# Edge stage: weighting number s moved from step s + 1 to step s of the round, on ScalarE alone

### What is the reference?

```python
qi = q[dst]; kj = k[src]; vj = v[src]
alpha = jnp.sum(qi * kj, axis=-1) / jnp.sqrt(jnp.float32(D))
m = jax.ops.segment_max(alpha, dst, num_segments=n)
ex = jnp.exp(alpha - m[dst])
denom = jax.ops.segment_sum(ex, dst, num_segments=n)
a = ex / (denom[dst] + 1e-16)
out = jax.ops.segment_sum(a[..., None] * vj, dst, num_segments=n)
```

### Which lines change?

Only the order of ACT's program in a round changes. Weighting s of chunk k - 1 stands in step s (before: in step s + 1, so that number 7 stood in the next round). The copy of the exponentials stands ahead of weighting 0 in step 0. So the order in a round was: weighting 7 of the older chunk, kept exponentials, marks, weighting 0, turned marks, weightings 1 to 6, exponential. It is now: kept exponentials, weighting 0, marks, weighting 1, turned marks, weightings 2 to 7, exponential. No operation is added or taken away, and the waits inside each helper are the same.

```diff
             def body(k):
                 nxt, prv = k.plus(1), k.plus(-1)
                 for s in range(SPC):
-                    if prv.step(s - 1):
-                        weight(*prv.step(s - 1))
+                    if s == 0 and prv.within(0, NCH):
+                        softmax_kept(prv)
+                    if prv.step(s):
+                        weight(*prv.step(s))
                     if s == SPC - 1 and k.within(0, NCH):
                         softmax_exp(k)
-                    if s == 0 and prv.within(0, NCH):
-                        softmax_kept(prv)
                     if k.within(0, NCH):
                         softmax_stage(k, s)
```

### What did one profiled run look like?

How to read it: one execution, slowest core, us unless ns; L and a number is a source line. 1 busy time by engine, 2 the same in 40 slices (tenths; PEclk the granted TensorE clock), 3 DMA queues, 4 the chain that set the end, 5 groups by cost and what they waited for, 6 DMA issues and landing times. The chain is left out here.

```text
span 2708.6 us, 50916 instructions
## 1 busy us (share of the span) xinstructions
PE 2151.3 (79%) x8980; PEld 1464.7 (54%) x8981; DVE 2083.8 (77%) x6467; ACT 1315.7 (49%) x4776; POOL 1422.3 (53%) x1563
## 2 busy tenths in 40 slices
PE   6999956877778778777777778748999998388880
PEld 3444533555455555555545555537888887266660
DVE  5766435999999999999999999946888887344446
ACT  1222200777677776677666767743434443122220
POOL 2333105766666666666666666413767777244440
PEclk9999976999999999999999999979999999699995
DMA  3333106776666666666666667433222222233338
GB/s 113 120 117 118 46 24 184 234 202 192 202 201 198 187 195 200 199 189 196 196 197 194 192 196 206 120 107 102 67 69 69 66 77 60 64 92 96 99 88 291
DMA packets 196244, 390.09 MB, mean 144 GB/s; under 512 B 41501, under 2 KB 113453, under 8 KB 196065
## 3 DMA queue, kind: packets, MB, share of 16 engines
q0 software_dynamic: 97024, 259.51, 34.0%
q1 hardware_dynamic: 91026, 121.99, 13.8%
q10 hardware_dynamic: 8015, 6.92, 0.8%
HBM read 326.99 MB, written 61.11 MB: 143 GB/s over the span
## 5 line engine op out<-in xcount | busy, mean ns | idle before, releaser
L888 POOL DMA_INDIRECT e_kv<-kv_rows,e_idx x880 | 860.6, 978 | 504.0 <-ACT e_wv L1070 229.4
L1070 ACT ACTIVATE e_wv<-e_kv,e_ex 128x65 f32<-128x65 f32 x3520 | 871.9, 337 | 125.8 <-PE e_pa L1133 122.3
L1123 PE MATMUL e_pq<-slots,e_ohT 125*128 x1760 | 506.1, 413 | 68.5 <-DVE e_ohT L920 52.2
L1133 PE MATMUL e_pa<-e_wv,e_oh 128*125 128x260 f32 x1760 | 504.6, 410 | 14.1 <-ACT e_wv L1070 5.7
L1123 PEld LDWEIGHTS e_pq<-slots,e_ohT 125*128 125x128 f32 x1760 | 321.9, 198 | 220.6 <-issue 184.8
L932 DVE TENSOR_TENSOR e_prod<-e_pq,e_kv 128x512 f32<-128x512 f32 x440 | 297.9, 677 | 70.9 <-issue 51.1
L1133 PEld LDWEIGHTS e_pa<-e_wv,e_oh 128*125 128x125 f32 x1760 | 303.0, 192 | 77.8 <-ACT e_wv L1070 13.6
L938 DVE TENSOR_REDUCE e_score<-e_prod 128x8 f32<-128x512 f32 x440 | 297.2, 676 | 5.4 <-issue 3.9
L1832 POOL DMA_INDIRECT expert_rows<-m_y,m_dest x108 | 127.5, 1181 | 191.1 <-DVE m_y L1914 183.9
L953 DVE SCALAR_TENSOR_TENSOR slots<-slots,e_keep,e_pa 125x260 f32 x440 | 208.8, 475 | 15.0 <-PE e_pa L1133 8.6
L1686 PE MATMUL d_pffn<-d_W,d_fT 128*125 128x256 f32 x800 | 187.7, 383 | 0.0
(11 more groups left out here) (292 smaller groups left out, 3326.0 us busy)
## 6 DMA issues: line engine op xcount, KB each, us to landing
e_rb<-step_rows SPq DMA_DIRECT2D x55, 512.0 KB, 5.3
e_kv<-kv_rows,e_idx POOLq DMA_INDIRECT x880, 3.8
m_tk<-token_rows SPq DMA_DIRECT2D x108, 126.0 KB
kv_rows<-n_kv SPq DMA_DIRECT2D x50, 252.0 KB
f_ya<-expert_rows SPq DMA_DIRECT2D x25, 448.0 KB
n_xt<-in_x_dram SPq DMA_DIRECT2D x25, 250.0 KB
skip_rows<-n_s SPq DMA_DIRECT2D x50, 125.0 KB
mixq_rows<-n_qm SPq DMA_DIRECT2D x50, 125.0 KB
```

The costliest lines, as they stand in the source:

```text
L888: pool.indirect_dma_start(out=kv[:, k.ring, s, j, :], out_offset=None, in_=kv_d[:, :], in_offset=bass.IndirectOffsetOnAxis(ap=idx[:, k.rin ...
L1070: m = act.activation(w4[:, j, h, :], kv[:, k.ring, s, j, D + h * VH:D + (h + 1) * VH], ACT.Copy, scale=ex[:, k.ring, h, 2 * s + j:2 * s + ...
L1123: m = pe.matmul(pq[s % 2][0:EP, j * D:(j + 1) * D], ohT[:, s % OR, j, :], c.slots[:, ds(n + 1, 1), 0:D].rearrange("p a d -> p (a d)"), sta ...
L1133: m = pe.matmul(pa[s % 2][0:P, 0:SLOT], oh[:, s % OR, j, :], wv[:, k.place(s), j, :], start=j == 0, stop=j == 1)
```

### How fast was the old version?

| what | value |
|---|---|
| time, median of 3 runs | 2711.15 us (2709.65 to 2719.89) |
| the profiled execution: its time | 2710.32 us |
| its span in the profile | 2708.6 us |
| DVE busy over the span | 2083.8 us (77%) |
| PE busy over the span | 2151.3 us (79%) |
| ACT busy over the span | 1315.7 us (49%) |
| POOL busy over the span | 1422.3 us (53%) |
| weighting activations (`e_wv`) | 3520, 871.9 us busy, 337 ns each |

### What happened to the run time?

About level: a run takes 0.23% more time than it did.

With the change the kernel takes 2720.99 us (median of 18 runs, 2714.30 to 2725.72), against 2715.15 us for the kernel before, timed 18 times as well (2708.71 to 2719.89). The ratio is 1.0023, with a 95% interval of 1.0014 to 1.0032: a loss of 4 to 9 us. Single runs scatter by more than that, so the two profiled executions (2725.72 us and 2710.32 us, spans of 2724.0 and 2708.6 us) must not be subtracted as they are. Inside them the edge stage can be taken by itself: from the first masked score to the last it lasts 1307.7 us after and 1300.3 us before, so 7.3 us of the difference arose there.

The account below looks back on a forecast made before the run. The prediction took VectorE to bound the edge rounds, busy 1073.96 of 1150 us. Its terms summed to 0 us on VectorE's path, so it expected no change: 2710 us, range 2702 to 2718 us.

Parts of the forecast that it names:

- 0 us on VectorE's path: Edge rounds: ScalarE's results move by a few us, no work is added, and VectorE's path changes by 0 us.
- the term put at 0: VectorE's 14 pauses, 47.4 us over 1150 us, once a turn of its loop: ScalarE's order does not touch them.
- yet gathered rows lie for most of a round before they are read: Weighting 7 ends 2 us sooner, so its gather can start sooner; counted as 0 us on VectorE's path.
- a possible gain: Gathers that start sooner may shorten some of VectorE's pauses; a smaller gain, no size given.
- VectorE is the limit: Edge rounds: VectorE busy 1073.96 of 1150 us; fewer than 29 us remain where it could be fed sooner.
- the prediction had 0.3 us: Marks behind weighting 0: TensorE's turn of the scores starts near 1202.9 in place of 1202.56, 0.3 us later.
- the prediction had 1.3 us: Turned marks end near 1205.5, VectorE's scan reads them at 1206.83: 1.3 us of slack remain.
- Weighting 7 runs right up to the exponential: Round's end: weighting 7 may hold the exponential some 0.2 us; TensorE turned its result over 2 us after it was there.
- The rival named: Turn of the scores 0.3 us late in each of 55 rounds: about 17 us, 2728 us; slower by over 0.5%: 0.09.

### Why was the prediction wrong?

The prediction was no change, 2710 us with a range of 2702 to 2718 us. The kernel took 2720.99 us against 2715.15 us, 1.0023 of the time before (1.0014 to 1.0032): a small loss, but a clear one, and within the 0.5% to which the prediction gave a chance of 0.83. That the time itself fell outside the range is in part bad luck: the kernel before came out 4 us higher over 18 runs than over the 3 runs that the range was built on (and at 2711.88 us over 34 runs in a later series), which counts for about as much as the loss of 5.8 us.

**The main cause.** The change moves weighting 7, the last of the eight steps in which ScalarE scales a chunk's gathered value rows, from the head of the next round to the end of its own. GpSimd may gather new rows into a step's buffer as soon as that step has been weighted, so step 7's gather is released about 2 us sooner. That brings its transfers to the start of a pause of VectorE: it is issued 1.3 us ahead of the pause, and before the change 0.9 us into it. VectorE, which sets the pace of the edge rounds, stands still once in three rounds, at the turn of its loop, ahead of a product that no other engine holds up. In each of the 15 pauses the trace has exactly one packet of the DMA queue that carries instructions, and the product that ends the pause follows 2.13 to 2.17 us after that packet's start in the mean of every kernel traced; VectorE seems to wait for its next instructions. With the change the packet starts 1.50 us into the pause in place of 1.24 us, with 203 gather packets in flight in place of 130, and the 15 pauses grow from 50.8 to 55.1 us. With weighting 7 alone moved they were 55.0 us and the time 1.0030 of before; with the whole change and only that gather held back they were 49.4 us and the time 1.0001 (0.9989 to 1.0013). That last run shows that the loss comes through the gather and not through ScalarE's order as such. That the pause is an instruction fetch is not shown by a run of its own; it is read from the packet. The Trainium skill, Runtime: NRT & Kernel Launch, section Instruction fetch mechanics, says that a taken branch to a target outside the current window forces a DMA fetch of the page before execution goes on; the trace agrees, with its one instruction packet in every pause, though it does not name the packet's engine.

**The step that failed.** The prediction added up 0 us on VectorE's path. It saw the pauses and set them aside: "they fall once a turn of its loop, and ScalarE's order does not touch them." Their number was not touched, their length was: the term put at 0 measured 4.3 us. ScalarE's order sets when gathers are released, and gathers in flight delay the packet that the pause waits for. Of the gather it said that it could start sooner, "yet gathered rows lie for most of a round before they are read"; that asks only when its data are needed, and not what else its transfer stands in the way of. The thought that gathers bear on VectorE's pauses did appear, but only as a possible gain. That gain exists: with weightings 0 to 6 alone moved the pauses were 46.7 us, 4.1 us shorter.

**What held.** VectorE is the limit: outside the pauses its idle time over 1150 us was 28.4 us, before 28.6 us. The chain that finds the segment maximum, which goes back and forth between VectorE, TensorE and ScalarE, has slack. Its marks, which ScalarE now makes behind weighting 0, let TensorE turn the scores 0.14 us later in the mean (the prediction had 0.3 us), and the turned marks still lay 2.16 us in the mean before VectorE's scan read them (the prediction had 1.3 us, before it was 3.07 us). Weighting 7 runs right up to the exponential, and in the round shown TensorE turned its result more than 2 us after it was there. The rival named, a late turn of the scores that reaches VectorE in every round, 17 us, did not happen: with weightings 0 to 6 moved and weighting 7 left the turn was as late as in the whole change (0.30 and 0.29 us after the masked scores), and the kernel was faster, 0.9980 (0.9970 to 0.9990).

**Why it is small.** Only the 15 pauses grow, by 0.29 us each. The change also holds two effects of opposite sign: releasing the gathers up to step 6 sooner empties the queue ahead of the pause (with weightings 0 to 6 alone moved, pauses of 46.7 us and 0.9980 of the time before); releasing step 7's gather sooner fills it again (with weighting 7 alone moved, 55.0 us and 1.0030). They do not add up: with both the pauses are 55.1 us, as with the second alone.

**What stays open.** The pauses are 4.3 us of the 7.3 us by which the edge stage of the one trace after is longer. Of the other 3 us, about 1.8 us lie in the third round of a turn, 23.58 us in place of 23.46, where VectorE was busy for 0.11 us longer a round. With the gather held back that round took 23.43 us, which would fit the gathers as a cause; with weighting 7 alone moved, where the gather is nearly as early, it took 23.50 us, which fits less well. With one trace each the cause stays open. Open too is the difference with weighting 7 alone moved: its edge stage was 5.2 us longer in the trace, its median time 8.7 us.

### What carries over to other kernels?

An engine that stands still at the turn of its loop may be waiting for its instructions, which come by DMA as the data do: look for the instruction queue's packet in the pause. A change on an engine with time to spare can then move the pace-setter without any wait between the two, through the transfers that it releases; ask of each transfer that moves not only when its data are needed, but what it will stand in the way of. Where a change has several parts, time them alone: here one part was worth 0.2% and the other cost 0.3%, and the two did not add up.

### What was not expected of the hardware?

- The pause has a floor. With no gather packet in flight, in a kernel that held the gathers of steps 6 and 7 back until the pause was over, it was still 3.15 us in the mean: the instruction packet started 0.92 to 1.22 us into it, and the first instruction ran 2.13 us after that start. With the change the pauses are 0.29 us longer in the mean than before, and the longest (4.22 us) lies 1.1 us over this floor.
- Without any gather the packet's start still fell into two groups, 0.92 to 0.97 us in ten pauses and 1.20 to 1.22 us in five. That step is as large as the mean delay by which the change costs time; what makes it is open.
- Of the six instruction packets in a turn of the loop only the one in the pause went with a stop of VectorE. ScalarE, whose loop turns at about the same place, showed no pause like VectorE's: in the kernel before its first weighting behind the turn came after 0.20 us of idle time where VectorE stood for 3.21 us. Why was not looked into.
- VectorE's one-hot compare of 125x256 ran for 330 ns at its shortest, 343 ns in the median and 586 ns at its longest. Of its 440 runs in the kernel before 54 took over 450 ns, and all of these started 0.48 to 0.61 us after a gather's start on GpSimd; only two other runs start there. A gather that moves can so shift VectorE's own times as well; no run here isolates it.
